# One order of single operations for TensorE, VectorE and ScalarE in a hybrid scan, expert and attention kernel

### What is the reference?

```python
x = x + scan_block(layernorm(x))     # A: input product, width-4 convolution, scan of 1024 steps, gate, output product, norm
x = x + experts(layernorm(x))        # F: 8 experts of 256 -> 256 -> 256, two chosen for each token
x = x + attention_mlp(layernorm(x))  # B: causal linear attention (16 heads of 16), then layer norm and MLP 256 -> 1024 -> 256
x = x + experts(layernorm(x))        # F again, same weights
# the scan, one step of time:
s = jnp.clip(s * A + b_t[:, None, :] * x_t[:, :, None], -10.0, 10.0)
y = jnp.sum(c_t[:, None, :] * s, axis=-1)
# inside B, after attention:
y = layer_norm(x, ln2_scale, ln2_bias)
y = jax.nn.gelu(y @ w1 + b1) @ w2 + b2
```

### What was edited?

The steps of the scan are now placed singly in VectorE's program (`scan(first, end)` instead of a number of pairs), the products of TensorE singly too (`u(n)` for two steps' inputs, `y(n)` for eight steps' outputs), and the three programs are written out as one order each. Copies of ScalarE that were one call are now two (`copy_set`, `copy_hi`), and the first GELU of a chunk stands at the end of the pass before. The scale and bias of the norm ahead of the MLP are multiplied into the MLP's first weights and bias once at the start, so that this norm is the plain one (`ln_apply`). The loads of a chunk's tokens (x, normed x, z) stand behind five of the scan's row loads instead of ahead of all. In the diff below, removed lines of the old programs are left out; they stand in the functions above.

```diff
-            def chunk_loads(i, more):
-                load_tokens(sp, i)
+            def chunk_loads(i, more, earlier=True):
                 for u in range(UNITS_U if more else UNITS_U - GROUPS_U):
+                    if u == TOKENS_AT:
+                        if earlier:
+                            tokens_free(i - 1)
+                        load_tokens(sp, i)
...
+            act.wait_ge(mlp_bias_made.sem, 1)
+            for k in range(KD):
+                act.activation(g["m_w1"][:, k, :], g["m_w1"][:, k, :], ACT.Copy, scale=g["ln2_s"][:, k:k + 1]).then_inc(mlp_scaled.sem, 1)
+            act.wait_ge(mlp_scaled.sem, KD)
+            act.wait_ge(mlp_bias_set.sem, 1)
...
+            def step(i, c, late):
+                gelu(late, 1)
+                gelu(late, 2)
+                gelu(late, 3)
+                copy_set(c, T_FFN1)
+                copy_hi(c, T_FFN1)
+                relu(c, 0, 0)
+                relu(c, 0, 1)
+                copy_comb(c, 0)
+                relu(c, 0, 2)
+                copy_set(late, T_FFN2)
+                relu(c, 0, 3)
+                relu(c, 0, 4)
+                relu(c, 0, 5)
+                copy_hi(late, T_FFN2)
+                relu(c, 0, 6)
+                relu(c, 0, 7)
+                copy_comb(late, 1)
+                relu(late, 1, 0)
+                relu(late, 1, 1)
+                relu(late, 1, 2)
+                relu(late, 1, 3)
                 copy_set(c, T_ATT)
...
+                copy_v(c)
+                relu(late, 1, 4)
                 copy_k(c, 0)
                 copy_k(c, 1)
...
+                relu(late, 1, 5)
+                relu(late, 1, 6)
                 copy_set(c, T_WO)
...
+                relu(late, 1, 7)
+                copy_set(c, T_MLP)
+                copy_hi(c, T_MLP)
+                gelu(c, 0)
+                copy_y(i)
+                spread_kv(c)
...
+            for m in range(MLP // P):
+                for k in range(KD):
+                    last = pe.matmul(TB[:, 2 * m:2 * m + 2], g["m_w1"][:, k, m * P:(m + 1) * P],
+                                     g["ln2_b"][:, k:k + 1].broadcast_to([P, 2]), start=(k == 0), stop=(k == KD - 1))
+            last.then_inc(mlp_bias_made.sem, 1)
...
+                u(0)
+                u(1)
+                turn_y()
+                mlp_second(0)
+                mamba()
                 mlp_first(late, 1)
...
+                u(2)
                 mlp_first(late, 2)
                 mlp_second(1)
...
+                u(3)
                 mlp_first(late, 3)
                 mlp_second(2)
...
+                u(4)
                 mlp_second(3)
...
+                u(5)
+                tpose_set(c, T_FFN1, xf_done[0])
+                y(0)
+                gate(c, 0)
+                if late is None:
+                    pe.wait_ge(weights_lo.sem, len(SPLIT))
+                first_layer(c, 0, 0)
+                u(6)
+                first_layer(c, 0, 1)
+                if_both(x3_done, late, 1)
+                second_layer(c, 0, 0)
+                turn_comb(c, 0)
+                first_layer(c, 0, 2)
+                bias(c, 0)
+                second_layer(c, 0, 1)
+                if_both(acc_set[0], c, 1)
+                tpose_set(late, T_FFN2, xf_done[1])
+                u(7)
+                second_layer(c, 0, 2)
+                first_layer(c, 0, 3)
+                u(8)
+                gate(late, 1)
+                first_layer(c, 0, 4)
+                second_layer(c, 0, 3)
+                u(9)
+                first_layer(c, 0, 5)
+                second_layer(c, 0, 4)
+                u(10)
+                first_layer(c, 0, 6)
+                y(1)
+                second_layer(c, 0, 5)
+                u(11)
+                second_layer(c, 0, 6)
+                first_layer(c, 0, 7)
+                u(12)
+                if_both(relued[0], c, F // P * (E - 1))
+                first_layer(late, 1, 0)
+                turn_comb(late, 1)
+                u(13)
+                second_layer(c, 0, 7)
+                u(14)
+                bias(late, 1)
+                if_both(acc_done[0], c, TILES * (E - 1))
+                second_layer(late, 1, 0)
+                if_both(relued[0], c, F // P * E)
+                first_layer(late, 1, 1)
+                y(2)
+                first_layer(late, 1, 2)
+                u(15)
+                if_both(acc_done[0], c, TILES * E)
+                second_layer(late, 1, 1)
+                u(16)
+                first_layer(late, 1, 3)
+                y(3)
+                second_layer(late, 1, 2)
+                if_both(acc_set[1], late, 1)
                 tpose_set(c, T_ATT, xl_done)
...
+                u(17)
+                first_layer(late, 1, 4)
+                if_both(relued[1], late, F // P * 2)
                 pe.wait_ge(tcopied[T_ATT].sem, tcopied[T_ATT].after(c, 1))
                 features(g["wk"], 0, k_made)
...
+                u(18)
+                if_both(acc_done[1], late, TILES * 3)
                 features(g["wk"], 1, k_made)
...
+                second_layer(late, 1, 3)
+                u(19)
+                values()
+                u(20)
                 pe.wait_ge(kT_done.sem, kT_done.after(c, 1))
                 features(g["wq"], 0, q_made)
...
+                pe.wait_ge(kT_done.sem, kT_done.after(c, 2))
+                pe.wait_ge(v_copied.sem, v_copied.after(c, TILES))
+                turn_k(0)
+                u(21)
                 pe.wait_ge(kT_done.sem, kT_done.after(c, 2))
                 features(g["wq"], 1, q_made)
...
+                second_layer(late, 1, 4)
                 pe.wait_ge(k_copied.sem, k_copied.after(c, 1))
                 turn_k(1)
...
+                u(22)
+                u(23)
                 pe.wait_ge(qT_done.sem, qT_done.after(c, 2))
                 pe.wait_ge(k_copied.sem, k_copied.after(c, TILES))
...
+                if_both(acc_done[1], late, TILES * 5)
                 scores()
...
+                u(24)
+                first_layer(late, 1, 5)
+                y(4)
                 pe.wait_ge(masked.sem, masked.after(c, 3))
                 pe.wait_ge(kv_set.sem, kv_set.after(c, 0))
                 from_states()
+                if_both(masked, c, 1)
+                second_layer(late, 1, 5)
+                u(25)
                 wait_apart(masked, masked.after(c, GH))
                 from_chunk(0)
...
+                u(26)
+                first_layer(late, 1, 6)
+                u(27)
                 from_chunk(1).then_inc(num_made.sem, 1)
+                y(5)
                 new_states(0).then_inc(kv_half.sem, 1)
...
+                tpose_set(c, T_WO, at_done, HB[1])
+                u(28)
                 wait_apart(kv_half, kv_half.after(c, 1))
                 new_states(1).then_inc(kv_made.sem, 1)
...
+                u(29)
                 pe.wait_ge(tcopied[T_WO].sem, tcopied[T_WO].after(c, 1))
...
+                attention_out()
+                second_layer(late, 1, 6)
+                y(6)
+                first_layer(late, 1, 7)
+                u(30)
+                pe.wait_ge(kv_added.sem, kv_added.after(c, 1))
+                tpose_set(c, T_MLP, yl_done)
+                u(31)
+                second_layer(late, 1, 7)
                 if late is not None:
...
+                    pe.wait_ge(relued[1].sem, relued[1].after(late, E * (F // P)))
                 mlp_first(c, 0)
...
+                y(OCTS - 1)
...
+            dve.wait_ge(mlp_bias_made.sem, 1)
+            dve.tensor_tensor(g["m_b1"][:], TB[:, 0:2 * MLP // P].rearrange("p (m u) -> p m u", u=2)[:, :, 0], g["m_b1"][:],
+                              ALU.add).then_inc(mlp_bias_set.sem, 1)
...
+            def scan_step(i, s):
+                for h in range(2):
+                    part = slice(h * HALF, (h + 1) * HALF)
+                    dve.wait_ge(stepped.sem, stepped.after(i, 2 * (s - 1) + h + 1))
+                    dve.tensor_tensor(decayed_state[:, part], state[:, (s - 1) % RING, part], decay[:, part],
+                                      ALU.mult).then_inc(decayed.sem, 1)
+                if s % 2 == 0:
+                    dve.wait_ge(u_made.sem, u_made.after(i, s // 2 + 1))
+                if s % YSTEPS == 0 and not (isinstance(i, int) and i == 0 and s < RING):
+                    dve.wait_ge(y_made.sem, y_made.after(i, (s - RING) // YSTEPS + 1))
+                for h in range(2):
+                    part = slice(h * HALF, (h + 1) * HALF)
+                    wait_apart(decayed, decayed.after(i, 2 * s + h + 1))
+                    dve._custom_dve(add_sat, out=state[:, s % RING, part], in0=decayed_state[:, part],
+                                    in1=U[s // 2 % 2][:, s % 2 * D + h * HALF:s % 2 * D + (h + 1) * HALF],
+                                    s0=LIMIT, s1=-LIMIT).then_inc(stepped.sem, 1)
...
+                scan(0, 1)
+                gate_y()
+                scan(1, 4)
+                add_tokens()
```

(144 more changed lines are left out.)

419 lines of the change are left out of this document (138 added, 281 removed).

### What does the profiler show before the change?

How to read it: one execution, slowest core, us unless ns; L and a number is a source line. 1 busy time by engine, 2 the same in 40 slices (tenths; PEclk the granted TensorE clock), 3 DMA queues, 4 the chain that set the end, 5 groups by cost and what they waited for, 6 DMA issues and landing times.

```text
span 2316.4 us, 59053 instructions
## 1 busy us (share of the span) xinstructions
PE 1998.9 (86%) x18400; PEld 1666.0 (72%) x18400; DVE 1715.8 (74%) x6417; ACT 516.6 (22%) x1078; POOL 260.9 (11%) x337
## 2 busy tenths in 40 slices
PE   7855788989898988989898989889898989899897
PEld 4432566878787877868787778778687877688786
DVE  4539777878787888778787878887887878787542
ACT  3330112122222222121212222221222122221221
POOL 0012002010101110010101110010101011100110
PEclk9865788999999999989998989999999999998998
DMA  7741100000000001000100101010001001010000
GB/s 254 222 119 31 30 12 22 14 25 12 19 23 12 25 12 30 12 26 14 27 12 15 26 11 26 12 30 12 25 13 29 12 12 30 11 27 7 6 2 10
DMA packets 100872, 73.51 MB, mean 32 GB/s; under 512 B 64488, under 2 KB 94448, under 8 KB 99568
## 3 DMA queue, kind: packets, MB, share of 16 engines
q1 hardware_dynamic: 100592, 69.91, 10.7%
HBM read 46.26 MB, written 23.59 MB: 30 GB/s over the span
## 4 chain that ended last, share of the span: by engine, by line
PE 54%; DVE 19%; issue 9%; SPq 7%; POOL 1%; DMA 1%; DVEq 1%; ACT 1%; POOLq 0%
PE bank L1068 17%; PE bank L1055 12%; DVE decayed_state L1390 6%; PE bank L1132 5%; DVE state L1400 4%; PE bank L974 4%; PE bank L989 3%; PE bank L1169 3%; PE bank L1010 2%; SPq L706 2%; SPq L724 1%; SPq L715 1%; PE bank L1202 1%; SPq L723 1%; SPq L722 1%
## 5 line engine op out<-in xcount | busy, mean ns | idle before, releaser
L1390 DVE TENSOR_TENSOR decayed_state<-state,decay 128x128 f32<-128x128 f32 x2048 | 567.7, 318 | 12.5 <-issue 8.7
L1400 DVE CUSTOM_DVE_ANT_0 state<-decayed_state,bank 128x128 f32<-128x128 f32 x2048 | 501.2, 285 | 61.5 <-PE bank L974 29.8
L1068 PE MATMUL bank<-f_w_sb,hs_whole 128*128 128x256 f32 x2048 | 510.1, 393 | 4.1 <-ACT hs_whole L879 4.1
L1068 PEld LDWEIGHTS bank<-f_w_sb,hs_whole 128*128 128x128 f32 x2048 | 382.5, 196 | 72.2 <-ACT hs_whole L879 21.7
L879 ACT ACTIVATE hs_whole<-bank,f_b_sb 128x256 f32<-128x256 f32 x512 | 214.7, 470 | 938.7 <-PE bank L1055 938.7
L974 PE MATMUL bank<-xrows,brows 128*128 128x256 f32 x1024 | 258.2, 345 | 87.1 <-DVE state L1400 53.4
L974 PEld LDWEIGHTS bank<-xrows,brows 128*128 128x128 f32 x1024 | 180.2, 212 | 130.4 <-issue 68.1
L1487 DVE SCALAR_TENSOR_TENSOR x<-bank,comb,x 128x256 f32<-128x256 f32 x256 | 111.8, 478 | 131.4 <-PE bank L1068 130.9
L989 PE MATMUL bank<-state,cblk 128*32 128x256 f32 x2048 | 156.4, 428 | 54.7 <-DVE state L1400 49.3
L1487 DVE SCALAR_TENSOR_TENSOR res<-bank,comb,res 128x256 f32<-128x256 f32 x256 | 112.1, 479 | 122.5 <-PE bank L1068 121.1
L801 POOL TENSOR_TENSOR m_ve<-m_mv,m_eps 128x2 f32<-128x2 f32 x96 | 19.2, 200 | 1539.8 <-DVE m_mv L1424 1539.8
(11 more groups left out here) (148 smaller groups left out, 2550.9 us busy)
## 6 DMA issues: line engine op xcount, KB each, us to landing
xrows<-xs_dram SPq DMA_DIRECT2D x512, 32.0 KB
brows<-bs_dram SPq DMA_DIRECT2D x1024, 2.0 KB
xt<-in_x SPq DMA_DIRECT2D x4, 1024.0 KB, 7.9
xn_dram<-xn SPq DMA_DIRECT2D x4, 1024.0 KB, 5.3
z_dram<-zT SPq DMA_DIRECT2D x4, 1024.0 KB, 4.1
f_w_sb<-in_f_w SPq DMA_DIRECT2D x2, 2048.0 KB
xs_dram<-xhi SPq DMA_DIRECT2D x4, 1024.0 KB, 4.6
xs_dram<-xlo SPq DMA_DIRECT2D x4, 1024.0 KB, 7.5
```

The source lines that it names most:

```text
L1068: last = pe.matmul(bank_[:, tile * D:(tile + 1) * D], hs_whole[:, slot, m, tile * P:(tile + 1) * P], w(m), start=(m == 0 and tile == 0 and ...
L1390: dve.tensor_tensor(decayed_state[:, part], state[:, (s - 1) % RING, part], decay[:, part], ALU.mult).then_inc(decayed.sem, 1)
L1400: dve._custom_dve(add_sat, out=state[:, s % RING, part], in0=decayed_state[:, part], in1=U[n % 2][:, s % 2 * D + h * HALF:s % 2 * D + (h + ...
```

### How long did it take before?

| what | value |
|---|---|
| time, median of 3 (lowest to highest) | 2313.54 us (2308.51 to 2318.12) |
| profiled execution: its own time | 2318.22 us |
| profiled execution: span | 2316.4 us |
| PE (TensorE matmul) busy | 1998.9 us, 86% of the span, 18400 matmuls |
| DVE (VectorE) busy | 1715.8 us, 74% |
| ACT (ScalarE) busy | 516.6 us, 22% |
| POOL (GpSimd) busy | 260.9 us, 11% |
| chain of waits that ended last | PE 54%, DVE 19%, issue 9%, SPq (the DMA issue queue) 7% |
| mean granted TensorE clock | 0.923 |

### What happened to the run time?

The edit saved 8.2% of the run time.

The changed kernel takes 2124.95 us (median of 4 runs, 2117.72 to 2130.5) against 2315.42 us (4 runs) of the kernel before: a ratio of 0.918, 95% interval 0.915 to 0.921. That is 190 us less, where the prediction had some 70 us and its range ended at 2190 us.

The account below looks back on a forecast made before the run. TensorE was taken as the bound, busy 114 of about 127 us a pass. Waits of 6.7 us removed less 1.5 us new, net about 5 us in 15 passes, plus 4 us at the start: 2313.5 - 75 + 4 = 2243 us, range 2190 to 2312.

Parts of the forecast that it names:

- The sum: Whole pass: 6.7 us of waits removed against about 1.5 us of new ones, net about 5 us in each of 15 passes.
- What bounds the kernel: Steady part: TensorE sets the time, busy 114 us of a pass of about 127 us, waiting some 13 us.
- the ceiling drawn from them: TensorE in a steady pass: a perfect order of the same products could save no more than some 13 us.
- the wait for the normed MLP input: TensorE's wait for late_turn: most of its 3.7 us covered by moving the norm earlier with three products between, 3.2 us saved.
- the wait for the state: The scan's outputs, now behind later work: about half of the 3.2 us wait covered, 1.6 us a pass.
- the routing result: TensorE's wait for routing: the 1.6 us wait should halve, 0.8 us saved a pass.
- the row load: TensorE's wait for late rows: 1.1 us a pass should go, the twelve token loads no longer standing ahead.
- expected new waits: About 1.5 us a pass, estimated: transposes of Y close behind their copy, and VectorE with less slack.
- the brake: VectorE, at 101 of then 122 us a pass, has less slack and will hold TensorE back here and there.
- the shorter norm: Norm ahead of the MLP: VectorE's first pass of it taken away, 0.45 us on the chain.
- scaling the weights: Start of the kernel: scaling the weights adds some 4 us, once.
- The strongest way to be slower: In-order coupled programs: wrong assumed durations stall each engine in turn, 3 us of net new waits a pass, about 2362 us.

### Why the prediction gave the direction and too small a gain

**Main cause.** The new order of the programs took 8.2% off the kernel's time (ratio 0.918), and the other two parts of the change added nothing to it that stands out of the noise. With the norm's scale and bias on VectorE again and the token loads ahead of the row loads again, so with the new orders alone, the kernel took 2121.95 us against 2124.95 us of the full change. In a steady pass the order took 9.4 us of TensorE's idle time (13.4 to 3.9 us) and 4.0 us of its busy time (114.7 to 110.7 us), since its products ran at a granted clock of 0.99 instead of 0.96. At the same granted clock the two orders have the same busy time: in passes at 0.97 it was 112.9 us before and 112.6 us after.

**The sum.** The forecast had 5.2 us a pass and 13.4 were measured. Of the 8.2 us between them, 4.0 are the clock and 4.2 are waits of TensorE that went or never came beyond those in the forecast. These two are the terms that failed; the next parts take them in turn.

**What bounds the kernel: partly right.** The forecast read TensorE as the bound, with some 13 us of waits in a pass of 127 us. Both readings hold. What failed here was the ceiling drawn from them: "a perfect order of the same products could save no more than that". It took the 114 us of busy time as fixed. In fact a part of it was time at 1.2 GHz, most plainly behind waits: with 0.91 us of work in one 4 us window, the next window had a granted clock of 0.50, and twelve matmuls filled it. The slower passes also had a low clock amid the attention's small products (0.58 in a window in which TensorE was busy for all 4.00 us); why the new order is rid of that is not shown. The order saved 13.4 us a pass and still left 3.9 us idle.

**Mis-sized: the clock, put at 0 us, measured 4.0 us a pass.** The forecast even quoted the granted clock of 0.97 for its window and did nothing with it; other passes of the same trace had 0.93 and were some 3.3 us longer. How a wait turns into slow products was shown by putting one wait back: with the MLP's input transposes moved ahead of the three products that cover VectorE's norm, the kernel took 2230.44 us, 105 us more. This is a little further forward than they stood in the old order, so the run shows the mechanism and not how much of the gain this placement has. A pass had 4.75 us more idle time and 3.5 us more busy time, at a clock of 0.96. The Trainium skill, in "TensorE: Matmul & The Clock Gate", section "HAM oscillation — how this bites in real kernels", describes a loop whose waits for data lower the clock at every turn, so that the products behind each wait pay as well. The trace of this run agrees: eight matmuls took 3.58 us behind the 4.71 us wait and 1.89 us ahead of it.

**Waits removed: right for those that were named, short in the rest.** The forecast took 3.2 us off the wait for the normed MLP input, 1.6 off the wait for the state, 0.8 off the routing result and 1.1 off the row load, 6.7 us. Measured were 3.55, 1.0, 1.65 and 1.2 us, 7.4 in all. Left out were the waits for the state ahead of an input product (1.05 us) and for the masked scores (1.0 us), both gone, and 0.9 us of smaller ones. The 1.5 us of expected new waits came to 0.9 us. So TensorE's idle time fell by 9.4 us where the forecast had a net 5.2. VectorE did not become the brake: it also idled less, 14.2 us a pass instead of 26.1.

**Credit given to the small parts: true of the old order, wrong for the new one.** The forecast laid the row load's wait to the token loads ahead of it. In the old order, with only the two small parts changed, that wait did go. But with the new order kept and the loads put back ahead the kernel took 2126.11 us, and the row wait did not return, most likely because in the new order the product that needs those rows stands later. It also let the shorter norm help cover the MLP input's wait. The forecast had 0.45 us for the shorter norm. Unfolded again, it cost 1.0 us of that wait a pass and the kernel took 2128.33 us. In the old order both parts together gave 19.5 us (2294.22 us), so they are worth something only where the order leaves their wait open.

**The number of passes and the start.** The forecast counted 15 passes and 4 us for scaling the weights. The count wasn't the error: 15 times the measured 13.4 us is 201 us, where the spans differ by 196. Eleven steady passes gave 148 us of it, the stretches ahead and behind another 48 us. The cost of the scaling can't be told from the runs: without it and with the longer norm the time was the same within the intervals.

**The strongest way to be slower.** The forecast feared that stale durations in an in-order program would stall each engine in turn. No such stall arose, but the sensitivity is real: the MLP's input transposes placed too early cost 105 us, while rounding ten placements of VectorE's scan up to pairs of steps costs only 22 us (2147.33 us).

**What stays open.** How much each placement carries was not taken apart, that of the MLP's input included, nor was the new order of ScalarE's program, with which two table loads of 1.28 us a pass went. In the old order, moving two operations (TensorE's second layer of the seventh expert behind the attention's output product, VectorE's accumulation of it behind the norm) so as to cover the same wait gave only 19 us (2291.96 us): the wait fell from 3.75 to 2.1 us, the clock behind it still fell to 0.57, and new small waits came. Adding the two small parts to that gave nothing more (2292.06 us), because some passes then spent some 12 us at 1.2 GHz.

### What carries over to other kernels?

When two in-order engines hand work to each other many times a pass, add up the waits of the busiest one first, but don't take its busy time for a floor: split that time by granted clock, and count what the products behind each wait would take at the full clock. Mending one wait in a tight order may pay little, as the rest of it and new small waits stay; an order for the whole pass, with the next long product of another chunk standing behind each handover, paid ten times as much here. Once such an order stands, small savings of work on the engine that idles are within the noise, while one misplaced handover can return half of the gain.

### What did the runs show of the hardware?

TensorE's clock also fell without a long wait. In the kernel before with the same two operations moved and both small parts (norm folded, token loads later), a wait of about 1 us amid the attention's small products (64 x 17 results) was followed by some 12 us at a granted clock of 0.50, in which the profile counts TensorE as busy for 2.00 of every 2.00 us. It did so in every third pass: a cycle of 125.5, 129.9 and 123.4 us. So a full busy share in the profile doesn't say that the clock is kept, and only the granted clock does.

The length of a wait didn't tell whether the clock would fall. With two operations moved in the old order, the clock was 0.57 in the 4 us behind a wait of 2.05 us. In the changed kernel every steady pass has a wait of 2.4 us for the state: in four of the twelve passes the granted clock stayed at 1.00, in the others it fell behind this wait (0.57 in 1507 to 1511 us, 0.50 in 1736 to 1740 us), and one of them has a clock of 0.97 and is 1.8 us longer than the rest.
